# Masks of the diagonal on VectorE, FFN stores on GpSimd's queue, and the last stage's loads asked for earlier and in parts

## The chip, the cores and the metric

The kernel runs on the 8 NeuronCores of one Trainium2 chip, all with the same program. Each core has its own TensorE (matmul), VectorE, ScalarE, GpSimd and SyncE and 16 DMA engines. A transfer is asked for on the queue of SyncE, ScalarE (both hardware queues here) or GpSimd (the software queue). The metric is the device time of the slowest core, in microseconds (us). An engine runs its instructions in order; engines wait for each other by semaphores.

## The reference, cut to what matters

```python
xn  = layernorm(x)                                    # x: 4 x 4096 x 2048
q, k, v = heads(xn @ W + b)                           # 16 heads of 128; rope on q and k
attn = softmax(q @ k.T / sqrt(128), axis=-1)          # over ALL 4096 keys
attn = attn * tril(ones(T, T))                        # mask after the softmax
o   = (attn @ v) @ Wo + bo
h   = square(relu(xn @ ternary(w_fc).T))              # 2048 -> 5120
x   = x + o + h @ ternary(w_proj).T
```

The mask comes after the softmax, so row maxima and sums run over all keys, but only causal tiles need to be kept, rescaled, masked on the diagonal, transposed and multiplied by v.

## The kernel before

Two cores share a batch. A core owns 2048 of the 4096 query rows (every second one) and computes keys and values for all rows. There are three stages.

**First stage** (`sync_first`, `gpsimd_first`, `tensor_first`): x comes in 32 tiles of 128 rows, VectorE and ScalarE normalise one, a DMA transposes it (`xown`, `xoth`), and TensorE makes the values, 128 groups of 16 matmuls. `v_item` sets their order: for the first 8 groups, 4 tiles against the first quarter of Wv and then the same 4 against the second; after that each new tile is used for two groups. VectorE makes the statistics of tile t after it has evacuated groups up to 2(t - 4) + 1 (`vector_first`), so a later tile is behind earlier groups. Then 72 groups of 16 make keys and the first queries.

**Second stage** (`*_second`): 16 heads, 8 units (`u`, 256 query rows, in two halves `vv`) each, and a unit is a window of 8 slots. In slot n TensorE makes score tile n (2 matmuls, 128 x 1024) into one of three PSUM buffers and then a share of background work written out by `windows()`: projections for the next head ("P"), first FFN layer ("F", 160 groups), attention times v ("A", two units in one group). VectorE takes the row maximum of each causal tile, ScalarE the exponential (into `p_big` or `p_sml` for causal tiles), and tile n + 3 needs the exponential of tile n. After a half unit VectorE forms the sum (`row_sum`), rescales its tiles (`scale_tile`), GpSimd multiplies the 128 x 256 elements on the diagonal by the mask (`mask_unit`, one slot later), and SyncE asks for the DMA transpose to `pt_big` or `pt_sml` (two slots later). The next unit but one writes the same `p_*`, so its first exponential waits for that transpose, and so does the "A" group. `slot` tables (`at_slot`, `scale_slots`, `tern_slots`) fix every engine's order. On SyncE's queue stand, in slot order, the transposes (L533), the weight blocks `fcst` (L526), the stores `hT_scr<-h_t` of the FFN's squares (L539), stores of o (L554), and the loads of a head.

**Last stage** (`*_third`): the second FFN layer and the output projection, in four quarters of 512 columns. In the first quarter 8 PSUM banks (row tiles 0 to 7) take 40 blocks of the FFN from `h_q` (`down_blocks`, L1318) and then 16 matmuls each of the output projection (`output_part`, L1305); after that each group `cg` from 8 to 63 is 40 + 16 matmuls in one bank (L1343, L1305). Weights come in strips `wst`, which VectorE turns ternary into `qpr` (`tern_proj`, 20 strips a quarter, L927 and L929). `strips_by(cg)` says how many strips stand ahead of evacuation `cg` (L995): the strips of the second quarter stand between the evacuations 8 to 15, none ahead of evacuation 7. The evacuation adds `x_c`, loaded by GpSimd's queue (L698), to which GpSimd adds the bias (L718). `wo_c` holds a quarter of Wo, loaded by `load_wo` (L689). Slot NTILE (1024) is the end of the score tiles.

## Time and profile before

| | |
|---|---|
| time, median of 3 runs | 3457.81 us (3419.75 to 3585.54) |
| profiled execution | 3399.23 us, span of its slowest core (4) 3397.7 us |
| spans of the cores | 3348.1 to 3397.7 us |
| busy, core 4 | PE 3158.8 (93%), DVE 1943.8 (57%), ACT 1599.4 (47%), POOL 718.7 (21%) |
| DMA | 673.94 MB, mean 198 GB/s |

PE is TensorE, DVE VectorE, ACT ScalarE, POOL GpSimd, SP SyncE; SPq and ACTq are the queues on which SyncE and ScalarE issue. L and a number is a line of the kernel. "a <- b" with an engine or DMA says who ended a wait. PEclk is the granted clock of TensorE as a share of 2.4 GHz.

### The profile page before, as it was taken

What the parts mean: (1) busy time and instruction counts of PE and PEld (TensorE: products, weight loads), DVE (VectorE), ACT (ScalarE), POOL (GpSimd) and SP (SyncE); (2) the same over time, 40 slices, a digit from 0 to 9 for tenths busy, and PEclk for the clock granted to TensorE, in tenths of its full rate; (3) what the DMA queues carried; (4) which work ended last, traced back from release to release, by engine and by line L of the source; (5) the groups of instructions that cost most, each with busy time, mean ns of one, the idle gap of its engine ahead of it and who ended that gap; (6) DMA issues with size and microseconds to landing.
All of it is one profiled execution on the core that took longest, in us unless ns stands there. A gap on an engine that the chain in (4) does not pass through costs nothing.

```text
span 3397.7 us, 49264 instructions; the slowest of 8 cores (3348.1 to 3397.7 us)
## 1 busy us (share of the span) xinstructions
PE 3158.8 (93%) x15322; PEld 1518.3 (45%) x15618; DVE 1943.8 (57%) x3309; ACT 1599.4 (47%) x2884; POOL 718.7 (21%) x947
## 2 busy tenths in 40 slices
PE   4999999998999899999999999999987979999998
PEld 1444444444544444444444544444443434444443
DVE  3553434457777687778877887888754132222200
ACT  2441223337777677777777887878760000000000
POOL 0111111112222222222222222222330221221221
PEclk8999999999999999999999999999998989999999
DMA  9999879967787787788878887777788698788753
GB/s 222 263 249 256 270 247 299 295 186 161 154 164 138 146 164 137 152 169 160 166 136 171 162 179 131 162 167 159 158 179 289 197 289 233 246 251 262 250 192 124
DMA packets 832863, 673.94 MB, mean 198 GB/s; under 512 B 684640, under 2 KB 742112, under 8 KB 813664
## 3 DMA queue, kind: packets, MB, share of 16 engines
q1 hardware_dynamic: 783696, 438.47, 54.0%
q0 software_dynamic: 35952, 116.95, 16.1%
q10 hardware_dynamic: 12960, 115.35, 9.5%
q8 instruction: 133, 2.18, 0.3%
q14 instruction: 122, 1.00, 0.1%
HBM read 447.82 MB, written 71.30 MB: 153 GB/s over the span
## 4 chain that ended last, share of the span: by engine, by line
PE 70%; DMA 13%; DVE 5%; issue 5%; SPq 5%; ACT 1%; POOL 1%; ACTq 0%; DVEq 0%; another core or an unknown queue 0%; POOLq 0%
PE psum L1161 13%; PE psum L1343 12%; PE psum L1247 11%; PE psum L1207 9%; PE psum L1237 8%; PE psum L1182 7%; PE psum L1305 5%; DMA pt_big<-p_big 4%; PE psum L1265 4%; SPq L533 3%; DMA pt_sml<-p_sml 3%; DMA x_c<-xp 3%; DVE negm L860 1%; DMA wst<-wpr 1%; DMA h_q<-hT_scr 1%
## 5 line engine op out<-in xcount | busy, mean ns | idle before, releaser
L1207 PE MATMUL psum<-krot,qrot 128*128 128x512 bf16 x2048 | 617.4, 383 | 76.4 <-ACT p_big L1064 56.3
L1247 PE MATMUL psum<-xown,qfc 128*128 128x512 bf16 x2488 | 628.5, 382 | 4.5 <-issue 0.7
L860 DVE TENSOR_REDUCE negm<-psum 128x1 f32<-128x1024 f32 x384 | 466.8, 1221 | 243.3 <-PE psum L1207 240.3
L1343 PE MATMUL psum<-qpr,h_c 128*128 128x512 bf16 x2195 | 494.5, 381 | 32.9 <-DVE qpr L929 30.5
L1064 ACT ACTIVATE p_big<-psum,negm 128x1024 bf16<-128x1024 f32 x320 | 355.7, 1114 | 177.3 <-DVE negm L860 112.8
L1064 ACT ACTIVATE psum<-psum,mfin 128x1024 f32<-128x1024 f32 x384 | 416.6, 1086 | 20.2 <-PE psum L1207 19.8
L1247 PEld LDWEIGHTS psum<-xown,qfc 128*128 128x128 bf16 x2560 | 251.6, 98 | 305.8 <-issue 8.3
L1343 PEld LDWEIGHTS psum<-qpr,h_c 128*128 128x128 bf16 x2240 | 218.6, 98 | 299.7 <-issue 37.5
L995 DVE TENSOR_TENSOR out_c<-psum,x_c 128x512 f32<-128x512 f32 x64 | 44.2, 691 | 523.5 <-POOL x_c L718 311.2
L1207 PEld LDWEIGHTS psum<-krot,qrot 128*128 128x128 bf16 x2048 | 193.3, 98 | 307.6 <-issue 130.4
L1161 PE MATMUL psum<-wv,xown 128*128 128x512 bf16 x1004 | 226.1, 385 | 47.6 <-DMA xown<-xn_t 46.4
L675 POOL TENSOR_TENSOR h_t<-relu 128x512 bf16<-128x512 f32 x160 | 180.7, 1129 | 362.9 <-ACT relu L1107 358.6
L1237 PE MATMUL psum<-xown,wq_t 128*128 128x512 bf16 x930 | 241.4, 383 | 5.2 <-ACT ke L1086 3.1
L1237 PE MATMUL psum<-xown,wk_t 128*128 128x512 bf16 x902 | 237.7, 385 | 3.9 <-issue 0.9
L1305 PE MATMUL psum<-wo,o_c 128*128 128x512 bf16 x1004 | 230.2, 380 | 1.1
L1041 ACT ACTIVATE pra<-pra 128x1024 f32<-128x1024 f32 x80 | 84.5, 1057 | 295.6 <-DMA pra<-wpr 295.6
L1161 PE MATMUL psum<-wv,xoth 128*128 128x512 bf16 x1004 | 220.4, 379 | 1.1
L1182 PE MATMUL psum<-xoth,wk_t 128*128 128x512 bf16 x1003 | 220.2, 379 | 1.1
L1265 PE MATMUL psum<-pt_big,v_hd 128*128 128x256 bf16 (+1 forms) x1664 | 208.3, 271 | 0.3 <-issue 0.3
L718 POOL TENSOR_TENSOR x_c<-x_c,bo_c 128x512 f32<-128x512 f32 x64 | 84.2, 1316 | 586.8 <-DMA x_c<-xp 533.9
L743 DVE TENSOR_TENSOR vst<-psum,bvq 128x512 bf16<-128x512 f32 x128 | 87.7, 690 | 189.2 <-PE psum L1161 176.7
L642 POOL TENSOR_TENSOR p_big<-p_big,mk_s 128x256 bf16<-128x256 bf16 x128 | 106.2, 830 | 409.5 <-DVE p_big L892 409.5
(105 smaller groups left out, 3834.3 us busy)
## 6 DMA issues: line engine op xcount, KB each, us to landing
h_c<-hT_scr ACTq DMA_DIRECT2D x28, 2560.0 KB, 13.3
fca<-wfc SPq DMA_DIRECT2D x80, 512.0 KB, 6.2
pra<-wpr SPq DMA_DIRECT2D x80, 512.0 KB, 6.5
fcst<-wfc SPq DMA_DIRECT2D x40, 1024.0 KB, 6.3
wst<-wpr SPq DMA_DIRECT2D x80, 512.0 KB, 9.3
x_t<-xp SPq DMA_DIRECT2D x32, 1024.0 KB, 6.5
o_c<-o_scr ACTq DMA_DIRECT2D x32, 1024.0 KB, 17.1
ksw<-ke POOLq DMA_DIRECT2D x192, 128.0 KB, 5.8
```

Of the source, the lines that this page charges most:

```text
L642: g.tensor_tensor(diag[:, :, c0:c0+128], diag[:, :, c0:c0+128], mk2[:], ALU.mult).then_inc(sem["masked"], 1)
L675: g.tensor_tensor(h_t[f % 4][:], relu_t[f % 2][:], relu_t[f % 2][:], ALU.mult).then_inc(sem["sq"], 1)
L860: v.tensor_reduce(negm[:, j, vv, t:t+1], src, axis=ax, op=ALU.max, negate=True).then_inc(sem["smax"], 1)
L1064: s.activation(dst, psum[:, c0:c0+1024], AF.Exp, bias=bias, accum_out=lsum[:, j, vv, t:t+1]).then_inc(sem["exp"], 1)
L1161: ins = t_.matmul(psum[:, bank:bank+512], src[:, cb, i*128:(i+1)*128], wv_b[q][:, cb, :], start=(cb == 0), stop=(cb == NCB-1))
L1182: ins = t_.matmul(psum[:, bank:bank+512], wt[:, cb*128:(cb+1)*128], src[:, cb, col:col+512], start=(cb == 0), stop=(cb == NCB-1))
L1207: ins = t_.matmul(psum[:, c0+b2*512:c0+(b2+1)*512], qrot[h % 2][:, i*128:(i+1)*128], krot[h % 2][:, :, b*256:(b+1)*256], start=True, stop= ...
L1237: ins = t_.matmul(psum[:, bank:bank+512], wt[:, cb*128:(cb+1)*128], xown[:, cb, col:col+512], start=(cb == 0), stop=(cb == NCB-1))
L1247: ins = t_.matmul(psum[:, bank:bank+512], qfc[fb % 2][:, cb*128:(cb+1)*128], xown[:, cb, tc*512:(tc+1)*512], start=(cb == 0), stop=(cb == ...
L1265: ins = t_.matmul(psum[:, b0+c0:b0+256], v_hd[h % 2][:, k*128:(k+1)*128], pt[:, k, c0:256], start=(k == 0), stop=(k == nb-1))
L1305: ins = t_.matmul(psum[:, bank:bank+512], o_t[:, h, c0:c0+128], wo_c[q % 2][:, h, :], start=False, stop=(h == NH-1))
L1343: t_.matmul(psum[:, bank:bank+512], h_c[z % 2][:, fb, c0:c0+128], qpr[q % 2][:, qslot(q, fb), :], start=(fb == 0), stop=False)
```

## The change

Five things, with line numbers of the kernel before. (1) The multiplication with the mask (`mask_unit`, 256 instructions) goes from GpSimd to VectorE, in the slot of the last rescaling; the transposes are asked for one slot after that instead of two. (2) The 160 stores `hT_scr<-h_t` go from SyncE's queue to GpSimd's, and the next `fcst` is asked for two slots later. (3) At the start the values use 6 tiles against the first quarter of Wv before the second, and the second quarter of Wv is asked for in four parts, each behind one more transposed tile. (4) Wo's quarters are asked for in four parts: the first in four windows of the last head, the others between evacuations; `h_q` 0 and 1, `wst` 0 to 3 and the first four `tern_proj` move to earlier slots. (5) In the first quarter of the last stage the output projection's matmuls stand between FFN blocks of 4 instead of behind them all; the banks are complete after the last FFN block.

```diff
 def v_item(gi):
-    if gi < 8:
-        return gi % 4, gi // 4
+    if gi < 12:
+        return gi % 6, gi // 6
...
 def v_pair(s):
-    if s < 4:
-        return s % 2, s // 2
+    if s < 6:
+        return s % 3, s // 3
...
         def sync_second(sy):
-                loads.setdefault(s + 2, []).extend(fb + 1 for fb in fbs if fb + 1 < NFB)
+                loads.setdefault(s + 4, []).extend(fb + 1 for fb in fbs if fb + 1 < NFB)
...
-                for u, v in scaled.get(slot - 2, ()):
+                for u, v in scaled.get(slot - 1, ()):
...
-                for f in h_store.get(slot, ()):
-                    fb, tc = f // 4, f % 4
-                    sy.wait_ge(sem["sq"], f + 1)
-                    sy.dma_start(out=hT_scr[2*tc:2*tc+2, :, fb, :].rearrange("c p n -> p c n"),
-                if slot == NTILE:
+                if slot == NTILE - 32:
+                    load_hq(sy, 0)
+                if slot == NTILE - 24:
+                    load_hq(sy, 1)
+                if slot == NTILE - 8:
                     load_wpr(sy, 0)
                     load_wpr(sy, 1)
-                    load_hq(sy, 0)
-                    load_hq(sy, 1)
-                if slot == NTILE + 9:
+                if slot == NTILE:
                     load_wpr(sy, 2)
                     load_wpr(sy, 3)
+                if slot == NTILE + 3:
                     load_hq(sy, 2)
...
         def gpsimd_first(g):
-            g.wait_ge(sem["xt0"], 16)
-            load_wv(g, 1)
+            for c in range(4):
+                g.wait_ge(sem[f"xt{c % 2}"], 16*(c//2 + 1))
+                load_wv_part(g, 1, c)
...
-        def mask_unit(g, u, vv):
         def gpsimd_second(g):
-                if slot == NTILE - 32:
-                    load_wo(g, 0)
+                if slot >= NTILE - 56 and slot < NTILE - 24 and slot % 8 == 0:
+                    load_wo(g, 0, (slot - NTILE + 56)//8)
...
-                for u, vv in scaled.get(slot - 1, ()):
-                    mask_unit(g, u, vv)
+                for f in h_store.get(slot, ()):
+                    fb, tc = f // 4, f % 4
+                    g.wait_ge(sem["sq"], f + 1)
+                    g.dma_start(out=hT_scr[2*tc:2*tc+2, :, fb, :].rearrange("c p n -> p c n"),
+                                in_=h_t[f % 4][:].rearrange("p (c n) -> p c n", c=2)
+                                ).then_inc(sem[f"hst{f % 4}"], 16)
...
         def gpsimd_third(g):
-                if cg == 9 or (cg % 16 == 4 and 1 <= q < 3):
-                    load_wo(g, q + 1)
+                first = 10 if q == 0 else 5
+                if q < 3 and first <= cg % 16 < first + 4:
+                    load_wo(g, q + 1, cg % 16 - first)
...
+        def mask_unit(v, u, vv):
+            j = ORDER[u % 8]
+            diag = p_unit(j, vv)[:, j*512:(j+1)*512].rearrange("p (s k) -> p s k", s=2)
+            c0 = vv*128
+            v.wait_ge(sem["scaled"], 2*u + vv + 1)
+            v.tensor_tensor(diag[:, :, c0:c0+128], diag[:, :, c0:c0+128], mk2[:],
+                            ALU.mult).then_inc(sem["masked"], 1)
...
         def tern_proj(v, i):
             if i == 20:
-                v.wait_ge(sem["hqd"], NFB//4)
+                v.wait_ge(sem["cg"], 8)
...
         def vector_second(v):
-                if slot in (NTILE + 6, NTILE + 7, NTILE + 11, NTILE + 13):
-                    tern_proj(v, (NTILE + 6, NTILE + 7, NTILE + 11, NTILE + 13).index(slot))
+                if slot in (NTILE - 2, NTILE - 1, NTILE + 5, NTILE + 6):
+                    tern_proj(v, (NTILE - 2, NTILE - 1, NTILE + 5, NTILE + 6).index(slot))
...
+                for u, vv in scaled.get(slot, ()):
+                    mask_unit(v, u, vv)
...
         def scalar_third(s):
-                if c == 5:
+                if c == 4:
                     for b in range(2):
                         s.wait_ge(sem[f"ost{b}"], 16*(NPAIR//2))
-                if c >= 6:
-                    load_oc(s, c - 6)
-                if c == 4:
+                    load_oc(s, 0)
+                if c in (5, 7, 8):
+                    load_oc(s, (5, 7, 8).index(c) + 1)
+                if c == 6:
...
         def down_blocks(t_, fb0, fb1, t0, t1):
-                                    qpr[0][:, qslot(0, fb), :], start=(fb == 0), stop=False)
-                if fb % 4 == 3 and t1 == 8:
+                                    qpr[0][:, qslot(0, fb), :], start=(fb == 0), stop=(fb == NFB-1))
+                    if fb == NFB-1:
+                        ins.then_inc(sem["cg"], 1)
+                if fb % 4 == 3 and fb < NFB-1 and t1 == 8:
...
         def tensor_third(t_):
-            down_blocks(t_, EARLY, NFB, 0, 8)
-            for cg in range(8):
-                t_.wait_ge(sem[f"oq{cg//2}"], 16)
-                output_part(t_, cg, o_c[cg//2], (cg % 2)*128)
+            down_blocks(t_, EARLY, 16, 0, 8)
+            for c in range(4, NFB//4):
+
+                if c in (5, 6, 8, 9):
+                    z = (5, 6, 8, 9).index(c)
+                    t_.wait_ge(sem[f"oq{z}"], 16)
+                    for half in range(2):
+                        output_part(t_, 2*z + half, o_c[z], half*128, False)
+                down_blocks(t_, 4*c, 4*c + 4, 0, 8)
```

SyncE in the second stage, one of the later heads, from the transpose of the unit with 24 blocks on. Before:

```order
L533 DMA_TRANSPOSE pt_big<-p_big 128x24x128 [waits s_masked,s_av]
L554 DMA o_scr<-o_sb_99 128x256 [waits s_oev]
L554 DMA o_scr<-o_sb_99 128x256
L533 DMA_TRANSPOSE pt_big<-p_big 128x24x128 [waits s_masked,s_av]
L533 DMA_TRANSPOSE pt_sml<-p_sml 128x12x128 [waits s_masked,s_av]
L539 DMA hT_scr<-h_t_92 128x2x256 [waits s_sq]
L533 DMA_TRANSPOSE pt_sml<-p_sml 128x12x128 [waits s_masked,s_av]
L539 DMA hT_scr<-h_t_93 128x2x256 [waits s_sq]
L539 DMA hT_scr<-h_t_90 128x2x256 [waits s_sq]
L539 DMA hT_scr<-h_t_91 128x2x256 [waits s_sq]
```

and now:

```order
L532 DMA_TRANSPOSE pt_big<-p_big 128x24x128 [waits s_masked,s_av] x2
L550 DMA o_scr<-o_sb_99 128x256 [waits s_oev]
L550 DMA o_scr<-o_sb_99 128x256
L532 DMA_TRANSPOSE pt_sml<-p_sml 128x12x128 [waits s_masked,s_av] x2
L532 DMA_TRANSPOSE pt_big<-p_big 128x20x128 [waits s_masked,s_av] x2
L550 DMA o_scr<-o_sb_98 128x256 [waits s_oev]
L550 DMA o_scr<-o_sb_98 128x256
```

The stores L539 and their waits for `sq` are gone from between the transposes; the two halves of a unit follow each other.

VectorE in the last head, the end of unit 125 (`p_sml`, rescaled) and the next weight block. Before:

```order
L863 TENSOR_REDUCE negm<-psum 128x1 [waits s_st]
L866 TENSOR_REDUCE mfin<-negm 128x1 [waits s_rmax]
L889 TENSOR_SCALAR p_sml<-p_sml,fac,lrec 128x1024 [waits s_d_lr]
L892 TENSOR_SCALAR p_sml<-p_sml,lrec 128x512
L860 TENSOR_REDUCE negm<-psum 128x1 [waits s_st]
L973 TENSOR_SCALAR qfc_95<-fcst,thr 128x2048 [waits s_fc,s_fg]
L860 TENSOR_REDUCE negm<-psum 128x1 [waits s_st]
```

and now:

```order
L860 TENSOR_REDUCE negm<-psum 128x1 [waits s_st]
L863 TENSOR_REDUCE mfin<-negm 128x1 [waits s_rmax]
L886 TENSOR_SCALAR p_sml<-p_sml,fac,lrec 128x1024 [waits s_d_lr]
L889 TENSOR_SCALAR p_sml<-p_sml,lrec 128x512
L898 TENSOR_TENSOR p_sml<-p_sml,mk_s 128x2x128 [waits s_scaled]
L857 TENSOR_REDUCE negm<-psum 128x1 [waits s_st]
L981 TENSOR_SCALAR qfc_95<-fcst,thr 128x2048 [waits s_fc,s_fg]
L857 TENSOR_REDUCE negm<-psum 128x1 [waits s_st]
```

One instruction more stands between the last rescaling and the next row maximum; it waits for `scaled`, which the instruction ahead of it raises.

TensorE in the first quarter of the last stage, from blocks 12 to 15 on (`h_q` FFN input, `o_c` attention output). Before:

```order
L1318 MATMUL psum<-qpr_108,h_q_114 128x512 x32
L1318 MATMUL psum<-qpr_108,h_q_115 128x512 x32
L1318 MATMUL psum<-qpr_108,h_q_116 128x512 x32
L1318 MATMUL psum<-qpr_108,h_q_114 128x512 x32
L1318 MATMUL psum<-qpr_108,h_q_115 128x512 x32
L1318 MATMUL psum<-qpr_108,h_q_116 128x512 x32
L1318 MATMUL psum<-qpr_108,h_q_114 128x512 x32
L1305 MATMUL psum<-wo_121,o_c_103 128x512 x32
L1305 MATMUL psum<-wo_121,o_c_104 128x512 x32
L1305 MATMUL psum<-wo_121,o_c_105 128x512 x32
L1305 MATMUL psum<-wo_121,o_c_106 128x512 x32
L1343 MATMUL psum<-qpr_108,h_c_101 128x512 x40
```

and now:

```order
L1328 MATMUL psum<-qpr_108,h_q_114 128x512 x32
L1328 MATMUL psum<-qpr_108,h_q_115 128x512 x32
L1314 MATMUL psum<-wo_121,o_c_103 128x512 x32
L1328 MATMUL psum<-qpr_108,h_q_116 128x512 x32
L1314 MATMUL psum<-wo_121,o_c_104 128x512 x32
L1328 MATMUL psum<-qpr_108,h_q_114 128x512 x32
L1328 MATMUL psum<-qpr_108,h_q_115 128x512 x32
L1314 MATMUL psum<-wo_121,o_c_105 128x512 x32
L1328 MATMUL psum<-qpr_108,h_q_116 128x512 x32
L1314 MATMUL psum<-wo_121,o_c_106 128x512 x32
L1328 MATMUL psum<-qpr_108,h_q_114 128x512 x32
L1360 MATMUL psum<-qpr_108,h_c_101 128x512 x40
```

The 128 matmuls on `wo` stood behind all FFN blocks; now they stand in four lots of 32 ahead of blocks 20, 24, 32 and 36.

## Rows read from the trace of the kernel before

**Rows 1.** The page: the chain of waits, shares of the span by engine.

```profile
PE 70%; DMA 13%; DVE 5%; issue 5%; SPq 5%; ACT 1%; POOL 1%; ACTq 0%; DVEq 0%; another core or an unknown queue 0%; POOLq 0%
```

**Rows 2.** Stretches: length, busy of PE, PEld, DVE, ACT, POOL, PEclk, DMA, GB/s.

```profile
0.00:62.00 62.00, 15.36 (x50) 5.93 (x52) 16.59 (x35) 15.26 (x21) 5.40 (x13) 0.85 0.97 229
...
743.00:2540.00 1797.00, 1679.69 (x8638) 849.39 (x8798) 1402.68 (x2581) 1369.15 (x2522) 453.61 (x570) 0.98 0.79 158
2540.00:2645.00 105.00, 79.15 (x353) 35.65 (x358) 38.38 (x37) 0.69 (x1) 5.06 (x5) 0.90 0.83 269
2645.00:2818.00 173.00, 141.83 (x622) 61.66 (x633) 52.98 (x59) 0.00 (x0) 41.87 (x51) 0.89 0.77 240
2818.00:3398.00 580.00, 565.06 (x2579) 257.21 (x2629) 112.28 (x126) 0.00 (x0) 114.63 (x149) 0.99 0.70 224
```

**Rows 3.** Waits, 743 to 2540 us: waiting <- releaser: us, times, longest.

```profile
DVE negm L860 <- PE psum L1207: 240.3, 169, 7.6
...
ACT p_big L1064 <- DMA pt_big<-p_big: 63.0, 24, 7.6
...
PE psum L1207 <- ACT p_big L1064: 56.3, 48, 5.7
...
PE psum L1265 <- DMA pt_sml<-p_sml: 27.0, 7, 11.5
...
PE psum L1207 <- ACT p_sml L1064: 18.6, 21, 2.3
```

**Rows 4.** Waits of SyncE's queue, the same stretch.

```profile
SPq L538 <- POOL h_t L675: 216.6, 71, 7.8
SPq L530 <- POOL p_big L642: 201.7, 79, 14.9
```

**Rows 5.** Groups by line, VectorE, same stretch: count, busy us, mean ns.

```profile
L901 DVE TENSOR_TENSOR ke<-ke,cos_w 128x1024 bf16<-128x1024 bf16 x60 | 42.7, 712 | 0.9 <-DMA ksw<-ke 0.9
...
L879 DVE RECIPROCAL lrec<-lrow 128x1 f32<-128x1 f32 x256 | 42.0, 164 | 27.0 <-DVE lf L875 0.8
...
L892 DVE TENSOR_SCALAR p_sml<-p_sml,lrec 128x1024 bf16<-128x1024 bf16 x64 | 30.8, 481 | 0.0
L892 DVE TENSOR_SCALAR p_sml<-p_sml,lrec 128x512 bf16<-128x512 bf16 x64 | 22.2, 347 | 0.3 <-issue 0.3
```

**Rows 6.** The same view, GpSimd.

```profile
L642 POOL TENSOR_TENSOR p_sml<-p_sml,mk_s 128x256 bf16<-128x256 bf16 x128 | 85.3, 667 | 400.8 <-DVE p_sml L892 400.8
L661 POOL DMA_DIRECT2D ksw<-ke x60 | 33.6, 561 | 172.2 <-ACT ke L1086 101.4 <-ACT ke L1089 59.0 <-issue 11.8
```

**Rows 7.** Timeline of TensorE, last stage: start, us, instructions [idle before].

```profile
2556.18 6.90 PE L1318 MATMUL psum<-qpr,h_q 128*128 128x512 bf16 x24 [10.73 <-DVE qpr L929]
...
2575.93 15.83 PE L1318 MATMUL psum<-qpr,h_q 128*128 128x512 bf16 x63 [4.30 <-DVE qpr L929]
...
2606.26 16.09 PE L1318 MATMUL psum<-qpr,h_q 128*128 128x512 bf16 x63 [6.27 <-DMA h_q<-hT_scr]
...
2644.68 27.79 PE L1305 MATMUL psum<-wo,o_c 128*128 128x512 bf16 x126
```

**Rows 8.** Waits, 2480 to 2850 us.

```profile
PE psum L1343 <- DVE qpr L929: 30.5, 9, 10.3
```

**Rows 9.** Timeline of VectorE: evacuations 0 and 7.

```profile
2648.54 0.69 DVE L995 TENSOR_TENSOR out_c<-psum,x_c 128x512 f32<-128x512 f32 x1 [27.53 <-PE psum L1305]
...
2698.11 0.69 DVE L995 TENSOR_TENSOR out_c<-psum,x_c 128x512 f32<-128x512 f32 x1 [5.70 <-POOL x_c L718]
```

**Rows 10.** Timeline of GpSimd: the bias for evacuation 10.

```profile
2755.28 1.26 POOL L718 TENSOR_TENSOR x_c<-x_c,bo_c 128x512 f32<-128x512 f32 x1 [32.34 <-DMA x_c<-xp]
```

**Rows 11.** Timeline of SyncE's queue: transposes of tiles 1 and 5.

```profile
24.83 19.64 SPq L435 DMA_TRANSPOSE xown<-xn_t  x1
...
73.73 1.91 SPq L435 DMA_TRANSPOSE xown<-xn_t  x1
```

**Rows 12.** Timeline of TensorE at the start.

```profile
61.05 0.59 PE L1161 MATMUL psum<-wv,xown 128*128 128x512 bf16 x1 [2.27 <-DMA xown<-xn_t]
```

More of the change, by code:

```diff
@@ L590, in load_wv, with load_wv_part @@
             for c in range(4):
[L591 to L592 removed]
+                load_wv_part(g, q, c)
+        def load_wv_part(g, q, c):
+            g.dma_start(out=wv_b[q][:, 4*c:4*c+4, :].rearrange("p c n -> p (c n)"),
+                        in_=d["wv"][q, :, c*2048:(c+1)*2048]).then_inc(sem[f"wv{q}{c}"], 16)
         def store_v(g, s):
@@ L676, in gpsimd_second, with load_wo @@
                                     ALU.mult).then_inc(sem["sq"], 1)
[L678 to L690 removed]
+        def load_wo(g, q, c):
+            if c == 0:
+                if q == 0:
+                    g.wait_ge(sem["st"], 64*(NH - 1))
+                    g.wait_ge(sem["pg"], 8*(NH - 1))
+                elif q == 1:
+                    g.wait_ge(sem["fg"], 4*NFB)
+                    g.wait_ge(sem["cg"], 8)
+                    g.wait_ge(sem["ptern"], 20)
+                else:
+                    g.wait_ge(sem["cg"], 16*(q - 1))
+            g.dma_start(out=wo_c[q % 2][:, 4*c:4*c+4, :].rearrange("p h n -> p (h n)"),
+                        in_=d["wo"][q, :, c*2048:(c+1)*2048]).then_inc(sem[f"wo{q % 2}"], 16)
         def load_xc(g, cg):
@@ L935, in vector_second @@
             tern_first, tern_second = tern_slots()
-            sums, scales, _ = scale_slots()
+            sums, scales, scaled = scale_slots()
             v.wait_ge(sem["const"], 48)
@@ L1297, in tensor_second, with output_part @@
                     pass
-        def output_part(t_, cg, o_t, c0):
+        def output_part(t_, cg, o_t, c0, last):
             q = cg // 16
@@ L1305, in output_part @@
                 ins = t_.matmul(psum[:, bank:bank+512], o_t[:, h, c0:c0+128],
-                                wo_c[q % 2][:, h, :], start=False, stop=(h == NH-1))
-            ins.then_inc(sem["cg"], 1)
+                                wo_c[q % 2][:, h, :], start=False, stop=(last and h == NH-1))
+            if last:
+                ins.then_inc(sem["cg"], 1)
         def down_blocks(t_, fb0, fb1, t0, t1):
```

29 lines of the change are left out of this document (3 added, 26 removed).

## The prediction

> **What bounds the kernel now.** I read the stretches first [rows 2]. In the first stage after 62 us and from 2818 us on TensorE is busy almost throughout; what the change can move lies in the first 62 us, in the second stage (743 to 2540 us) and in the first two stretches of the last one. In the second stage TensorE is busy 1679.7 of 1797 us, so it is the bound, with 117 us idle and a mean granted clock of 0.98: it ran part of that time at the lower of its two levels, 1.2 GHz. Two hundredths of 1680 us are 34 us, so each idle us costs about 0.29 us more through the clock. DVE is idle for 394 us, the DMA engines are 0.79 busy.
>
> Next the chain of waits [rows 1]: TensorE holds 70% of it, DMA 13% and SyncE's queue 5%, much more than DVE's 5%. In a stage whose loads are asked for long ahead, transfers on the chain can only be the transposes. The waits say where [rows 3]: TensorE waited 27.0 us straight for `pt_sml`, and 56.3 + 18.6 us for exponentials, while ScalarE had itself waited 63.0 us, 24 times, until a transpose had read `p_big`. Three score buffers absorb part of ScalarE's wait; I put 27 of the 74.9 us down to transposes, a bit over a third. That makes 54 us of TensorE's 117. SyncE's queue [rows 4] stood 201.7 us waiting for GpSimd's masks on `p_big`, as meant, but also 216.6 us for squares whose stores (L539) stand between transposes; a transpose behind such a store is late for a reason that has nothing to do with it.
>
> In the last stage [rows 7] TensorE stops three times in the first quarter for 10.73, 4.30 and 6.27 us, and at the second quarter's weights for 30.5 us in all [rows 8].
>
> **Masks and stores, second stage.** GpSimd loses 256 masks of 0.67 us and gains 160 issues of 0.56 us [rows 6], less work than before, and no engine waits for the stores but the squares four groups later; I cost them at nothing. Their cover is GpSimd's idle time, 1343 of 1797 us [rows 2]. SyncE loses those stores and their 216.6 us of waits. A transpose is asked for one slot (1797/1024 = 1.75 us) earlier, and the mask ahead of it gets 0.3 us shorter: some 2 to 2.5 us. ScalarE's waits average 63.0/24 = 2.6 us, so over half of them should go and the long ones (7.6 and, at TensorE, 11.5 us) shrink. I take 60% of 54, 32 us, with the clock 41 us. The bounds are 0 and 54 (70 with the clock).
>
> DVE gains 256 masks. No row shows one. Rescaling takes 347 ns for 512 and 481 ns for 1024 elements [rows 5], so 0.26 ns an element on a base of 213 ns; the product of two bf16 tiles of 1024 takes 712 ns, so 0.49 ns an element on that base, and 256 elements cost 213 + 125 = 338 ns, between the 164 ns of the smallest operation there and GpSimd's 667 ns. The wait for its own `scaled` costs what L879's wait for its predecessor does, 27.0/256 = 0.1 us. Together 0.44 us, 113 us for 256. What lies behind it is the next row maximum, for it the exponential, and TensorE two or three tiles later. DVE still has 394 us of idle time, 240.3 us of it waiting for scores [rows 3], so most is hidden. DVE's 5% of the chain is 170 us of its 1944 busy (9%); the masks stand in the fullest slots, behind up to four rescalings, so I take twice that share, 18%: 20 us. Bounds: 0 and 113. Second stage: -41 + 20 = **-21 us**.
>
> The Trainium skill (VectorE: DVE Perf Modes, The perf-mode tier table) caps `tensor_tensor` on bf16 at twice the base rate and gives 1224 ns for 2048 elements; an estimate by that page is 0.15 us a mask, 64 us with the waits, and the stage would come to -30 us instead. The rows of this kernel, with their base cost, decide here.
>
> **The start.** Before, TensorE's last stop is for tile 3, at 61.05 us [rows 12], with 125 groups of 3.45 us behind. With six tiles against the first quarter, tile 5 is the sixth item instead of the eleventh. Its statistics stand behind evacuation 3 and its transpose was asked for at 73.73 us [rows 11], 12.7 us after tile 3's group began; the transfer I put at 6 us, an estimate between the 1.91 and 19.64 us that the issues held the queue. So tile 5 is there 18.7 us after tile 3, with 123 groups behind: the stage ends 443 us after tile 3's arrival instead of 431. It gains only if tile 3 comes 12 us earlier. Tile 1's transpose held the queue 19.64 us while four parts of Wv moved; with one part I expect tiles 1 to 3 some 10 us earlier. **+2 us**, bounds -8 (all 19.64) and +12 (nothing).
>
> **The last stage.** From 2540 us to the end of the eighth output part (2644.68 + 27.79 = 2672.5 us) [rows 7] TensorE has 448 matmuls of 0.217 us and 4 us of attention, 101 us of work in 132.5. The first stop (10.73) goes: strips 2 and 3 stood on SyncE's queue behind the last transposes and their `tern_proj` late. The third (6.27) goes: 28 us of output matmuls between the blocks give the transfers time. The second stays, since strip 4 is still behind the last store of o. I take 22 of the 31 us as gained, T0 = 2650 us.
>
> But now evacuation 0 can begin only at T0, not 27 us ahead of group 8. Before, it ran at 2648.54 and evacuation 7 at 2698.11 [rows 9], one every 7 us, because each waits for an `x_c` transfer; the strips of the second quarter stand behind evacuation 7. TensorE did groups 8 to 15 until 2672.5 + 97 = 2769 us, and got through group 16 after 8.6 us of work and about 35 us of stops (30.5 us [rows 8] and the low clock behind them), at 2813 us: 164 us after evacuation 0. That chain on DVE, GpSimd and the queues isn't made shorter by an earlier TensorE. From 2650 it ends at 2814. What shortens it is Wo in four parts: `x_c` of evacuation 10 took over 32 us behind Wo's four loads [rows 10]; I take 10 back, so 2804 us, **-8 us**. The stop at the second quarter grows to some 48 us while those ahead shrink. Bounds: -31 (all 32 us come back and all of T0) and +23 (T0 stays at 2672.5). From 2818 us on nothing moves.
>
> **Sum.** -21 + 2 - 8 = -27 us. Against the profiled execution, 3399.2 us, that is 3372 us. The median of the runs shown is 3457.8, 58.6 us above it, the lowest run 20.5 us above; the forecast for a median is 3457.8 - 27 = **3431 us**.
>
> **The rivals**, all as medians. (a) *Full relief*: with the queue clear, hardly a transpose is waited for, and the masks hide. -70 + 5 in the second stage, -31 in the last, -7 at the start: 3355 us. For it speak the 5% of the chain that SyncE's queue itself holds; against it the single waits of 7.6 and 11.5 us, longer than the lead. (b) *No relief*: the transposes are slow because the DMA engines are busy (0.79), not because they are asked for late. Then 10 us at most come back: -10 + 20 + 2 - 8 = +4, 3462 us. For it speaks DMA's 13% of the chain against 5% for the queue; against it the 216.6 us of foreign waits. The Trainium skill (DMA: Bandwidth & Descriptors, Issuing engines are not separate DMA queues) says that transfers of all issuing engines share the same 16 DMA engines and that spreading them saves only the sequencer's time, which speaks for (b). (c) *The last stage turns worse*: T0 hardly moves and the late evacuations push the second quarter's strips back: +23, and +12 at the start: 3472 us. (d) *VectorE becomes the bound, slower*: each mask delays the next row maximum, ScalarE and TensorE, all 113 us reach the end and no relief comes: +113 + 2 - 8, 3565 us. It decides for slower once some 75 us, two thirds of the masks' time, are on the path and nothing comes back. Against it: 394 us of idle DVE.
>
> **How the numbers follow.** Forecast 0.40, (a) 0.22, (b) 0.20, (c) 0.08, (d) 0.10. The range leaves out (d) and the best half of (a): 3350 to 3495 us, which also covers the scatter of medians. 2% is 69 us, about what a measurement of this kernel tells from no change. Faster by more: most of (a) and a tail of the forecast, 0.26; slower by more: (d) and a little of (c), 0.12; within: 0.62.
>
> **What would show it.** The queue's waits for squares gone and the transposes' waits at ScalarE and TensorE down to a half or less; masks on DVE at 0.3 to 0.35 us and TensorE's idle before L1207 by DVE not up by more than 20 us; tile 3 near 50 us and the first stage ending within 5 us of 743; T0 near 2650 relative to a second stage of 1797, and a stop ahead of the second quarter that is longer than 30.5 us. Wrong would be: transposes as late as before (b), DVE's idle time for scores collapsing (d).

## The result, and the profile after

The changed kernel takes 3433.64 us (median of 20 runs), the kernel before 3419.52 beside it: a ratio of 1.0048 with a 95% interval of 1.0025 to 1.0071, so some 16 us slower. The forecast was 27 us faster. Its range of 3350 to 3495 us holds the time, but the sign is wrong, and the sum has to be taken apart. That the forecast median, 3431 us, lies 3 us from the measured one is luck: 27 us were taken off the median of three runs, 3457.81 us, and twenty runs of the same kernel have 3419.52.

The first view is the set of stage borders, read on every core from the first and last matmul of each stage's line, as a mean over the eight cores; T0, as in the prediction, is the start of group 8, the first behind the eight banks. It is worked out from the traces and used for all kernels below. In some executions the cores of one die or of both run longer at a lower clock; the ratios leave these out, and where the traced execution is one (e6, e15, e16), the four cores of the other die are read.

| us, mean of 8 cores | first stage | second stage | first down matmul to T0 | T0 to the end | last matmul |
|---|---|---|---|---|---|
| before | 745.4 | 1773.1 | 129.3 | 715.0 | 3362.8 |
| changed | 755.5 | 1790.0 | 110.3 | 735.4 | 3391.2 |
| difference | +10.1 | +16.9 | -19.0 | +20.4 | +28.4 |
| forecast | +2 | -21 | -8, both together | | -27 |

The table sets one traced execution of each beside the other (3399.23 and 3424.48 us), 25 us apart where the ratio says 16, so some 10 us in it are the scatter of single executions.

The stretches of the changed kernel's slowest core (length; busy PE, PEld, DVE, ACT, POOL; PEclk; DMA share; GB/s) answer to [rows 2]:

```profile
0.00:62.00 62.00, 16.99 (x48) 5.99 (x48) 16.59 (x35) 15.70 (x21) 4.08 (x11) 0.86 1.00 202
...
754.00:2559.00 1805.00, 1689.91 (x8800) 846.38 (x8799) 1460.65 (x2840) 1366.94 (x2522) 384.67 (x472) 0.98 0.79 159
2559.00:2673.00 114.00, 103.99 (x488) 47.68 (x487) 35.79 (x37) 0.69 (x1) 6.46 (x8) 0.97 0.73 231
2673.00:2843.00 170.00, 117.48 (x503) 48.59 (x502) 52.33 (x56) 0.00 (x0) 39.87 (x51) 0.81 0.79 243
```

TensorE works 104 of the 114 us ahead of T0 (the gain), and then only 117 of 170 us, at a mean clock of 0.81 (the loss). The waits of the second stage answer to [rows 3, 4]; the stores `hT_scr` are now GpSimd's, and the wait of SyncE's queue for squares is gone:

```profile
DVE negm L857 <- PE psum L1216: 178.6, 120, 8.6
ACT p_big L1072 <- DVE negm L857: 162.7, 169, 6.7
...
PE psum L1216 <- ACT p_big L1072: 67.8, 56, 9.9
```
```profile
SPq L529 <- DVE p_big L898: 483.3, 85, 14.6
SPq L529 <- DVE p_sml L898: 150.6, 82, 4.0
SPq L524 <- DVE qfc L985: 120.6, 19, 9.3
```

Two readings offer themselves for the 17 us: ScalarE waits 162.7 us for row maxima (mean of the cores 115 before, 160 after), which the masks on VectorE would explain, and TensorE waits longer for exponentials into `p_big` (41 before, 64 after). The runs tell them apart; the first turns out to cost nothing on balance.

### The profile page after: what moved, and what is told of

Its sections match the earlier page's. It is cut to its first block, busy times and chain, and to the rows that moved or that the text cites. A ratio compares the mean times of both kernels' runs of the same rounds, so it can differ in the third digit from the quotient of the medians.

```text
span 3422.6 us, 49559 instructions; the slowest of 8 cores (3373.4 to 3422.6 us)
## 1 busy us (share of the span) xinstructions
PE 3180.2 (93%) x15618; PEld 1514.9 (44%) x15618; DVE 2008.3 (59%) x3565; ACT 1597.0 (47%) x2884; POOL 651.6 (19%) x851
## 4 chain that ended last, share of the span: by engine, by line
PE 66%; DMA 16%; DVE 6%; SPq 5%; issue 5%; ACT 1%; ACTq 0%; POOL 0%; DVEq 0%; POOLq 0%
PE psum L1170 13%; PE psum L1256 12%; PE psum L1360 12%; PE psum L1216 9%; PE psum L1246 8%; PE psum L1314 5%; PE psum L1274 4%; DMA fca<-wfc 4%; SPq L532 3%; DMA pt_sml<-p_sml 3%; DMA pt_big<-p_big 2%; DMA wst<-wpr 2%; DVE negm L857 2%; DMA x_c<-xp 2%; DMA h_q<-hT_scr 1%
## 5 line engine op out<-in xcount | busy, mean ns | idle before, releaser
L1360 PE MATMUL psum<-qpr,h_c 128*128 128x512 bf16 x2240 | 500.5, 382 | 52.5 <-DVE qpr L935 52.5
L1072 ACT ACTIVATE p_big<-psum,negm 128x1024 bf16<-128x1024 f32 x320 | 356.4, 1116 | 210.5 <-DVE negm L857 162.7
L1246 PE MATMUL psum<-xown,wk_t 128*128 128x512 bf16 x960 | 249.4, 387 | 0.0
L747 DVE TENSOR_REDUCE fcr<-fca 128x1 f32<-128x1024 f32 x80 | 97.3, 1217 | 167.4 <-DMA fca<-wfc 167.4
```

The costliest lines, as they stand in the source:

```text
L1072: s.activation(dst, psum[:, c0:c0+1024], AF.Exp, bias=bias, accum_out=lsum[:, j, vv, t:t+1]).then_inc(sem["exp"], 1)
L1246: ins = t_.matmul(psum[:, bank:bank+512], wt[:, cb*128:(cb+1)*128], xown[:, cb, col:col+512], start=(cb == 0), stop=(cb == NCB-1))
L1360: t_.matmul(psum[:, bank:bank+512], h_c[z % 2][:, fb, c0:c0+128], qpr[q % 2][:, qslot(q, fb), :], start=(fb == 0), stop=False)
```

## The experiments

All kernels are put together from the two versions, so each edit is one piece of the diff above. "Before" with one part added comes first.

**One part at a time.** (e1) the start, (e2) masks on VectorE with the transposes one slot behind, (e3) the stores on GpSimd with the loads of the FFN's weights four slots behind, (e4) the last stage.

> The kernel before with the change at the start alone (values of six tiles first, the second quarter of Wv in parts behind tiles). Theory, the order: tile 5 stands sixth in the order and its chain, not the transfers, sets when TensorE runs through. The first stage ends 8 to 12 us later than before (745.4 us, mean of the cores), the second stage and the last keep their lengths within 5 us, and the time is 8 to 12 us longer. Rival, the start pays itself back: what is late at the start lets the later transfers arrive, the second stage is shorter by as much, and the time is the same within 3 us.

> The kernel before with the masks on VectorE and the transposes one slot behind the rescaling alone; stores, start and last stage as before. Theory, masks: they hold up the row maxima, so ScalarE waits some 45 us more for negm and the second stage is 10 to 20 us longer than before (1773 us, mean of the cores); its start and the last stage stay. Rival, the stores: masks and earlier transposes are worth 10 us or more of relief (second stage at 1763 us or less), and the 17 us of the changed kernel come from the stores on GpSimd's queue or the later loads of the third matrix.

> The kernel before with the FFN stores on GpSimd's queue and the loads of the FFN's ternary weights four slots behind instead of two, alone; masks stay on GpSimd, transposes two slots behind. Theory, masks at fault: this part is free of cost, the second stage is 1773 us or up to 10 us shorter since transposes no longer stand behind the squares. Rival, the stores: the issues on GpSimd delay its masks and squares or the weights come late, and the second stage is 15 us or more longer.

> The kernel before with the change of the last stage alone (early loads, output parts between the blocks of the down projection, Wo in parts). Theory, a chain that isn't TensorE's: from the first down matmul to the first group of the second half it takes 110 us instead of 129, from there to the end 735 us instead of 715, and the time is within 5 us of before. Rival: the 20 us behind came from what the other parts left late in the second stage (the state of the queues at its end); with the second stage as before the rest takes 715 us and the time is 15 to 20 us shorter.

| us, mean of 8 cores | first stage | second | to T0 | T0 to end | ratio to before (95%) |
|---|---|---|---|---|---|
| e1 start | 754.9 | 1771.3 | 129.2 | 713.5 | 1.0036 (0.9989 to 1.0083) |
| e2 masks, transposes | 744.5 | 1788.3 | 129.7 | 713.0 | none |
| e3 stores, loads | 744.6 | 1841.8 | 133.5 | 714.1 | 1.0195 (1.0149 to 1.0241) |
| e4 last stage | 746.0 | 1770.3 | 109.5 | 733.9 | 0.9999 (0.9965 to 1.0033) |

Each part stays in its stage: the untouched second stages scatter between 1769 and 1778 us over all runs, the untouched first stages between 743 and 748. Each length here is that of one execution, so a difference of 5 us says little. The start costs 9.5 us and nothing pays it back; its time, 12 us longer, is not clear of the scatter. The last stage gives 20 us and takes 19. Both theories held there. In the second stage the parts don't add up: +15 and +69 alone, +17 together. With GpSimd's masks behind the stores in one queue, the masks and so the transposes come late: ScalarE waits 84 us for `pt_big` in e3 and 42 before, TensorE 42 us for `pt_sml` and 25 before (means of the cores). With the masks gone that price goes too (e15, below). So a part of the stores' cost depends on the masks, and what is left had to be split further.

**The last stage, split.** (e5) early loads and Wo in parts without the interleaving. (e6) e4 with the second quarter's strips moved ahead:

```
 def strips_by(cg):
-    return 20 + max(0, cg - 7)*5//2 if cg < 16 else ...
+    return min(40, 28 + cg) if cg < 16 else ...
 # tern_proj: the waits for the end of the down projection
-            if i == 20:
+            if i == 32:
```

> The kernel before with the early loads of the last stage and Wo in parts alone; the eight output parts stand behind the whole down projection, as before. Theory, interleaving: evacuations 0 to 7 run again 27 us ahead of the first group of the second half, so the way from there to the end is back at 715 us or less (mean of the cores), while the way from the first down matmul to it keeps about half of the gain (115 to 122 us instead of 129); the time is 5 to 12 us shorter than before. Rival, Wo in parts: its four transfers between those of x_c slow the evacuations whatever the order, and T0 to the end stays near 734 us.

> The kernel before with the whole change of the last stage, and the ternary strips of the second quarter moved ahead: 8 of the 20 before evacuation 0, then one before each evacuation. Theory, the chain of strips behind evacuation 7 holds the second quarter up: with it away TensorE's stops at that quarter's first group go (50 us, and the lower clock behind them), the way from T0 to the end is 675 to 695 us instead of 734, the way to T0 stays near 110 us or rises by up to 8 for the added transfers, and the time is 35 to 55 us shorter than before. Rival, the transfers: strips and x_c share engines that are full already, the strips only push the loads of h and o back, T0 comes 10 us or more later and T0 to the end stays over 715 us: no change in all.

e5: 117.9 us to T0 and 716.4 behind it, 3389.07 us in its one execution beside 3407.9 and 3422.4 for before. The parts of Wo are innocent, the interleaving costs the 18 us behind T0. e6 (ratio 0.9873, 0.9793 to 0.9953): 109 to 110 us to T0 and 703 to 708 behind it (706.1 in the mean), against 736.3 for the same four cores of e4. The theory of the strips' chain held, short of the size I gave it (675 to 695). The timelines show why. Changed kernel, VectorE (start, us, what; idle time before it in brackets), evacuations 0 to 2, 7 and the first strip of the second quarter:

```profile
2671.47 1.29 DVE L1003 TENSOR_TENSOR out_c<-psum,x_c 128x512 f32<-128x512 f32 x2 [43.42 <-PE psum L1328]
2689.56 0.69 DVE L1003 TENSOR_TENSOR out_c<-psum,x_c 128x512 f32<-128x512 f32 x1 [16.80 <-POOL x_c L715]
...
2736.30 0.69 DVE L1003 TENSOR_TENSOR out_c<-psum,x_c 128x512 f32<-128x512 f32 x1 [12.12 <-POOL x_c L715]
2737.11 0.75 DVE L933 TENSOR_SCALAR qpr<-wst,thr 128x1024 bf16<-128x1024 f32 x1
```

and TensorE, the longest and the last of its 15 stops at group 16, 52.5 us together:

```profile
2791.50 1.01 PE L1360 MATMUL psum<-qpr,h_c 128*128 128x512 bf16 x2 [16.69 <-DVE qpr L935]
...
2837.43 1.01 PE L1360 MATMUL psum<-qpr,h_c 128*128 128x512 bf16 x2 [3.49 <-DVE qpr L935]
```

VectorE idles 43 us for the first evacuation while the strips need nothing that the down projection holds: the first twelve go into memory that was free since the last transpose was read. What holds them is the program order, behind evacuation 7, and a wait for the end of the down projection at strip 20 that only strips from 32 on need. In e6 the same place on core 1 has two stops left, one for the last strip, one for Wo:

```profile
2750.71 1.01 PE L1369 MATMUL psum<-qpr,h_c 128*128 128x512 bf16 x2 [14.29 <-DVE qpr L946]
2765.95 5.72 PE L1323 MATMUL psum<-wo,o_c 128*128 128x512 bf16 x16 [14.23 <-DMA wo<-wo]
```

**The second stage, split.** (e7) e2 with `scaled.get(slot - 2)` for the transposes, as before. (e8) e3 with `s + 2` for the loads.

> The kernel before with the masks on VectorE, the transposes still two slots behind the rescaling. Theory, VectorE: the masks' cost stands at the row maxima and has nothing to do with the transposes; ScalarE's wait for negm is again near 164 us and the second stage is 15 to 25 us longer than 1773 us, as late transposes add to it. Rival: the earlier transposes cost, since they take the DMA engines from others or stand ahead of other loads on SyncE's queue; then the second stage is back at 1773 us or less.

> The kernel before with the FFN stores on GpSimd's queue alone; the FFN's ternary weights are loaded two slots behind, as before. Theory, the masks stand behind the stores on GpSimd: the second stage is 50 to 75 us longer than 1773 us, as with both. Rival, the later loads of the weights were at fault: it is within 15 us of 1773.

e7: 1768.3 us. The masks on VectorE cost nothing on balance; my theory fell. ScalarE's wait for `negm` is as long there (156 us) as in the changed kernel (160), and little of it reaches TensorE: its waits for exponentials grow from 60.5 to 68.8 us, while its wait for `pt_sml` falls from 25.2 to 14.0 (means of the cores), for the masks are ready sooner (SyncE's queue waits 148 us for those on `p_big`, and 195 before). e2 against e7 says that the earlier slot costs 20 us. e8: 1820.6 us, so of e3's 69 us the later loads are 21, the stores ahead of GpSimd's masks 48.

**The start, split,** and (e11) the changed kernel with the slot alone undone.

> The kernel before with the values' order of six tiles alone; the second quarter of Wv is loaded whole behind the first transpose, as before. Theory, the order: it alone costs what the change at the start costs or more; the first stage ends at 755 us or later (mean of the cores; 745.4 before). Rival, the parts of Wv: they slow the later transposes, the order is innocent, and the first stage ends at 748 us or sooner.

> The kernel before with the second quarter of Wv in parts, each behind a transpose, alone; the order of the values as before. Theory, the order: the parts themselves cost nothing and bring tiles 1 to 3 some 5 to 10 us sooner, the first stage ends at 740 to 746 us. Rival, the parts: with four tiles in the first rows the second quarter is needed sooner, TensorE waits for it, and the first stage ends at 752 us or later.

> The changed kernel with one thing undone: the transposes are asked for two slots behind the rescaling again; masks stay on VectorE, the stores on GpSimd's queue. Theory, the transposes' slot: it was the 17 us that the second stage lost, masks and stores are free together, and the second stage is 1766 to 1776 us (mean of the cores; 1790 in the changed kernel); start and last stage as in the changed kernel. Rival, the masks: they hold VectorE up by 60 us of work wherever the transposes stand, and the second stage stays at 1785 us or more.

e9: first stage 759.6 us, as the theory had it; e10: 751.2, near the rival's number, and TensorE does wait 4.7 us for Wv there. No expectation had both costing: the order 14 us, the parts 6 (hardly clear of the scatter), together 9.5. e11: 1809.2 us, the wrong way: my second theory, the slot, fell as well. In the changed kernel the earlier slot is worth 19 us, in e2 it cost 20. What differed were the stores' queue and the loads' place.

**The loads' place.** (e13) the changed kernel, (e14) e7, (e15) e7 with the stores on GpSimd:

```
 # e13: -    loads.setdefault(s + 4, [])...      e14: the reverse
 #      +    loads.setdefault(s + 2, [])...
```

> The changed kernel with one thing undone: the loads of the FFN's ternary weights stand two slots behind their product instead of four. Theory, the loads' place: the 1 MB load lands between the transposes of a crowded place, ScalarE's stop of 15 us there goes, and the second stage is 1768 to 1778 us (mean of the cores; 1790 in the changed kernel). Rival, the queue's order in general: with the stores gone from SyncE's queue the long stop comes at another load, and the stage stays at 1785 us or more.

> Masks on VectorE, transposes two slots behind, stores on SyncE's queue, and the loads of the FFN's ternary weights four slots behind instead of two: beside the run without that last edit (second stage 1768 us). Theory, the loads' place: the stage is 1783 to 1795 us, with a stop of ScalarE of over 10 us behind a load. Rival, the stores: without them on GpSimd's queue the loads' place is free, and the stage is within 5 us of 1768.

> Masks on VectorE, transposes and loads two slots behind, and the FFN stores on GpSimd's queue: beside the run with the stores on SyncE's queue (second stage 1768 us). Theory, the loads' place: the stores cost nothing once no mask stands behind them, and the stage is within 6 us of 1768. Rival, the stores: their issues and transfers cost what is left of the difference to the changed kernel with late transposes (1809 us), 20 us or more.

| second stage, us | loads at s + 2 | loads at s + 4 |
|---|---|---|
| stores SyncE, transposes -2 | 1768.3 (e7) | 1804.6 (e14) |
| stores SyncE, transposes -1 | 1788.3 (e2) | |
| stores GpSimd, transposes -2 | 1769.9 (e15; e7's same four cores 1773.3) | 1809.2 (e11; same four cores 1807.0) |
| stores GpSimd, transposes -1 | 1763.1 (e13) | 1790.0 (changed) |

All have the masks on VectorE. Loads two slots later cost 36, 37 and 27 us, whatever the rest, and 21 with the masks on GpSimd (e3, e8). e15 is the least sure of these: two of its four cores lost some 35 us in the first stage. With the loads back the stage takes 1763.1, 1765.7 and 1756.9 us in the three kernels that have all the rest (e13, e17, e18), some 11 us less than before; half of that, between e7 and these, is due to stores and slot together. The weights themselves are not late: no core has VectorE waiting for `fcst` in any of these kernels. The trace shows where the time goes. Changed kernel, SyncE's queue and then ScalarE, core 1; the second and third lines of ScalarE are its stops in two other heads:

```profile
2041.69 3.74 SPq L532 DMA_TRANSPOSE pt_big<-p_big  x1
2045.53 0.58 SPq L525 DMA_DIRECT2D fcst<-wfc  x1
2046.27 12.37 SPq L532 DMA_TRANSPOSE pt_big<-p_big  x1
2058.74 1.94 SPq L550 DMA_DIRECT2D o_scr<-o_sb  x2
2060.83 13.31 SPq L532 DMA_TRANSPOSE pt_sml<-p_sml  x2
```
```profile
2073.00 1.11 ACT L1072 ACTIVATE p_big<-psum,negm 128x1024 bf16<-128x1024 f32 x1 [15.12 <-DMA pt_big<-p_big]
...
973.78 1.11 ACT L1072 ACTIVATE p_big<-psum,negm 128x1024 bf16<-128x1024 f32 x1 [7.83 <-DMA pt_big<-p_big]
...
1733.29 1.11 ACT L1072 ACTIVATE p_big<-psum,negm 128x1024 bf16<-128x1024 f32 x1 [9.79 <-DMA pt_big<-p_big]
```

e13, same queue, same place, same core:

```profile
2044.81 0.34 SPq L525 DMA_DIRECT2D fcst<-wfc  x1
2046.70 9.58 SPq L532 DMA_TRANSPOSE pt_big<-p_big  x2
2056.38 2.07 SPq L550 DMA_DIRECT2D o_scr<-o_sb  x2
2058.60 6.37 SPq L532 DMA_TRANSPOSE pt_sml<-p_sml  x2
```

With the load ahead of a pair of transposes, the two hold the queue for 9.58 us; with it between them, the second alone holds it 12.37 us. GpSimd issues the exchanges of K's halves and a 512 KB weight at 2048.5 to 2049.6 us in the changed kernel, three us behind the 1 MB load, and at 2053.5 to 2054.6 in e13, nearly nine behind it. Every core of the changed kernel has this stop, of 6 to 15 us, and one of 5 to 13 us at the same place of two other heads, near 975 and 1740 us, with the same order of load, transposes and exchanges (read on core 1): 27 us together in the mean. e13's core 1 has no stop over 3.3 us for `pt_big` in the whole stage, and e14's core 1 has three of 8.75, 9.61 and 14.72 us at these places. The stop of 15.12 us passes on: TensorE idles 13.43 us. Over the stage (means of the cores) ScalarE's wait for `pt_big` is 45.5 us in the changed kernel and 15.8 in e13, TensorE's for exponentials 85.7 and 61.2, and the clock 0.98 against 0.99. So the 27 us are shown to hang on the loads' place, and to come by way of these stops. That the meeting of the transfers makes the transposes slow is read from these rows; the number of bytes that meet there was not varied. And it takes more than a load within a pair: in e13 one falls so at 1279.44 us, the exchanges 3.7 us behind it, and ScalarE stops for no more than this:

```profile
1298.71 1.11 ACT L1072 ACTIVATE p_big<-psum,negm 128x1024 bf16<-128x1024 f32 x1 [3.25 <-DMA pt_big<-p_big]
```

**Versions that gain.** (e12) masks on VectorE with transposes at -2, start and stores as before, and the last stage with `28 + cg*3//2` strips ahead and Wo's second quarter from evacuation 4 on. (e16) the same, with the strips of the later quarters within eleven evacuations. (e17) e13's second stage, before's start, e16's last stage. (e18) e13 again, timed.

> Masks on VectorE with the transposes two slots behind, start and stores as in the kernel before, the last stage of the change with the strips of the second quarter spread from before evacuation 0 to evacuation 8 (28 + 3*cg/2 strips ready before evacuation cg) and the second quarter of Wo asked for from evacuation 4 on. Theory, the chain of strips: T0 to the end 680 to 690 us (706 with the strips one by one), to T0 110 us, second stage 1768 us: 45 to 55 us shorter than before, in time too. Rival, the transfers: Wo and strips together overload the DMA engines behind T0, x_c comes late, and T0 to the end stays at 700 us or more: 30 us shorter than before or less.

> As the version with the strips from before evacuation 0 on (T0 to the end 710 us, 3336 us for the end of the mean core), and the strips of the third and fourth quarters in the first eleven evacuations of the quarter before, instead of spread over all of it. Theory, the chain of strips, again: the four stops at the third quarter's first group (23 us) go, with the lower clock behind them, T0 to the end is 683 to 690 us, and the time is 50 to 65 us shorter than before. Rival, the transfers: strips, x_c and h_c in a shorter time run into one another, T0 to the end stays over 700 us, and the time is 30 to 45 us shorter.

> The changed kernel with the three repairs together: the start as before, the loads of the FFN's ternary weights two slots behind again, and the strips of the later quarters and the second quarter of Wo spread as in the best version so far. Theory, the parts add up: first stage 745 us, second stage 1763 us, to T0 109 us, T0 to the end 685 us (means of the cores), 3302 us for the end of the mean core, and a time 60 to 70 us shorter than before. Rival, transposes and stores help only as long as nothing else changes: the second stage comes out at 1770 us or more, as with the stores on SyncE's queue, and the time is at most 58 us shorter.

> The changed kernel with the loads of the FFN's ternary weights two slots behind again, timed. Theory, the loads' place: its second stage is 1763 us again (within 5 us; 1790 in the changed kernel) and it is 5 to 20 us faster than the changed kernel, that is the same as before or up to 10 us faster. Rival, chance: the second stage is back at 1775 us or more and the time is, like the changed kernel's, 10 us or more above before.

e12: 710.3 us behind T0 (3364.9 and 3376.2 us in two executions), with stops of 13.3, 4.3, 4.7 and 1.0 us at the third quarter's first group: the chain had moved to the next quarter. The rival's number, but not its reason. e16 took those away: 685.3 us, ratio 0.9815 (0.9735 to 0.9894). e17: 744.8, 1765.7, 110.0, 681.1, last matmul 3301.6, ratio **0.9797 (0.9767 to 0.9827)**, 3334.5 against 3409.0 us: 1.7 to 2.3% faster than the kernel before, and the end of the mean core is where the parts add up to (3302 expected). Through the last stage TensorE has hardly a stop left; all of over 1 us, from the first down matmul to the end of core 1:

```profile
2544.61 3.61 PE L1328 MATMUL psum<-qpr,h_q 128*128 128x512 bf16 x16 [1.23 <-DVE o_sb L961]
2553.92 22.74 PE L1328 MATMUL psum<-qpr,h_q 128*128 128x512 bf16 x96 [5.70 <-DVE qpr L935]
...
2737.72 8.79 PE L1360 MATMUL psum<-qpr,h_c 128*128 128x512 bf16 x40 [1.57 <-DVE out_c L1003]
2751.03 8.79 PE L1360 MATMUL psum<-qpr,h_c 128*128 128x512 bf16 x40 [1.06 <-DVE out_c L1003]
```

e18 has a second stage of 1756.9 us, so e13's is no chance; its time stays unclear (3390.1 and 3421.9 us).

## Why the prediction was wrong, step by step

Between the forecast of -27 us and the +28 of the mean core lie 55 us: 27 from the loads, 11 from a relief that came too small, 8 from the start and 9 from the last stage.

- **Second stage, -21 forecast, +17 measured.** The failed step is one that the sum left out: the diff asks for the FFN's loads two slots later, and the prediction has no term for it. It costs 27 us in the changed kernel (e13). It is no issue cost; in three heads it puts a 1 MB transfer between two transposes, where others start as well. What the sum did price comes to -10 us (1763.1 against 1773.1), where -21 was forecast. This step alone would not have saved the forecast: with the loads back (e13) the mean core ends at 3363.4 us, as before (3362.8).
- **Relief of the transposes (-32, with the clock -41).** Half of the mechanism was right: ScalarE's wait for `pt_big` falls from 42 to 16 us once the loads are back. But the term was too large. It was read on the core with the longest wait (63.0 us, where the mean core has 42), and what the transposes gave ScalarE the row maxima took: in e13 its waits for transposes are 34 us shorter than before and those for row maxima (`negm` and `mfin`) 33 longer (means of the cores), and TensorE's waits for exponentials stay where they were (60.5 before, 61.2 in e13). Only its wait for `pt_sml` fell, from 25 to 17 us. And the gain from the slot depends on the stores' queue: with the stores left on SyncE's queue the earlier slot costs 20 us (e2), and TensorE waits 31 us for `pt_sml` there and 14 in e7. Why the slot turns round with the stores' queue is not settled.
- **Masks (+20, at 338 ns each).** They take 293 ns on `p_big` and 448 on `p_sml` (why they differ stands at the end), and their own wait is 13.4 us for 128, 0.1 us each, as costed. The path share was wrong: 0 us on balance, not 20 (e7). The estimate of 0.15 us, worked out from the Trainium skill (VectorE: DVE Perf Modes, The perf-mode tier table), falls: it shortened that page's time for 2048 elements in proportion, though the page counts a fixed part in it. Here too a base cost stays when the tile shrinks (481 ns for 1024 elements and 347 for 512 in [rows 5], 293 for the 256 of a mask), as the prediction argued. Rows of this run:

```profile
L898 DVE TENSOR_TENSOR p_sml<-p_sml,mk_s 128x256 bf16<-128x256 bf16 x128 | 57.3, 448 | 13.4
```
- **Stores at nothing.** Right within the scatter (e15 against e7), and right only because the masks left GpSimd: with them, 48 us (e8).
- **Start (+2, bounds -8 to +12), measured +10.** Tile 1 came 7.8 us earlier (41.70 us, where TensorE began with it at 49.52 before, first line below), near the 10 said, but tiles 2 and 3 did not: TensorE still waits for tile 3 to 63.09 us (61.05 in [rows 12]). Tile 3's transpose held the queue 12.09 us where it was 5.37 before; it is 10.06 and 10.14 us in the other two runs with Wv in parts (e1, e10) and 6.78 in e9, with Wv whole, so the remaining parts of Wv are the likely reason. Tile 5 came 15.6 us behind tile 3, near the 18.7 costed.

```profile
49.52 9.26 PE L1161 MATMUL psum<-wv,xown 128*128 128x512 bf16 x32 [17.65 <-DMA xown<-xn_t]
...
41.70 5.53 PE L1170 MATMUL psum<-wv,xown 128*128 128x512 bf16 x16 [8.48 <-DMA xown<-xn_t]
...
63.09 3.61 PE L1170 MATMUL psum<-wv,xown 128*128 128x512 bf16 x16 [2.27 <-DMA xown<-xn_t]
69.94 5.07 PE L1170 MATMUL psum<-wv,xown 128*128 128x512 bf16 x16 [3.23 <-DMA xown<-xn_t]
78.67 3.83 PE L1170 MATMUL psum<-wv,xown 128*128 128x512 bf16 x11 [3.66 <-DMA xown<-xn_t]
```
- **Last stage (-8), measured +1.** T0 19 us earlier (22 forecast): right, and so was the warning that the chain from evacuation 0 would keep it. The mis-sized term is that chain: forecast 154 us, it took 171.5 (2671.47 to 2843). Evacuations 0 to 7 took 65 us instead of the 49.6 of [rows 9], and Wo in parts gave nothing back: behind its four parts stand waits for `x_c` of 13.2, 10.4, 10.1 and 5.5 us instead of one of 32. Why the first evacuations slowed was not tested. The stops ahead of the second quarter grew to 52.5 us, near the 48 said.
- **The rivals.** (b), no relief, had the sign and was 10 us or so off in size (+4 us forecast, some 16 measured), but not for its reason: relief was there once the loads stood back. The page that spoke for it (the Trainium skill, DMA: Bandwidth & Descriptors, Issuing engines are not separate DMA queues) says that transfers from all queues share the same engines. e15 against e7 agrees with it, 3 us between the two queues on the same cores, and so do the transposes of SyncE's queue that are slow beside transfers from GpSimd's. (c) had the start's price and the strips pushed back, but T0 did move. (d) was nowhere near: 60 us more of VectorE cost nothing on balance.

## What to carry over

Price every row of a diff that moves a transfer, even by two slots: here the one left out outweighed those that were costed. A wait that grows is no cost until something behind it is late (in e7 ScalarE waits 41 us more for `negm`, and TensorE 8 us more for exponentials), while stops of 5 to 15 us in three places where transfers meet made 27 us. A wait that shrinks is no gain either if another on the same engine takes its place. When a stage ahead is made faster, look in the program order of the next chain for work that stands behind a wait it does not need; moving it took 30 us off the way behind T0 (e4 to e6), and 54 once it was done for every quarter and Wo's second quarter was asked for sooner (735.4 to 681.1, the changed kernel to e17).

## What was unexpected of the hardware

VectorE had 95 us of masks more (128 of 448 ns and 128 of 293) and its busy time in the second stage grew by only 60 (1401.5 to 1461.2, mean of the cores). Other instructions of it changed their length. Before and changed, the same lines of one core (4), and two of the changed kernel alone:

```profile
L875 DVE SCALAR_TENSOR_TENSOR lf<-lsum,fac 128x4 f32<-128x4 f32 x256 | 71.9, 281 | 4.4 <-ACT psum L1064 1.7 <-issue 1.1
```
```profile
L872 DVE SCALAR_TENSOR_TENSOR lf<-lsum,fac 128x4 f32<-128x4 f32 x256 | 43.0, 168 | 4.5 <-ACT fac L1075 3.0
...
L889 DVE TENSOR_SCALAR p_sml<-p_sml,lrec 128x1024 bf16<-128x1024 bf16 x64 | 37.5, 586 | 0.0
...
L898 DVE TENSOR_TENSOR p_big<-p_big,mk_s 128x256 bf16<-128x256 bf16 x128 | 37.5, 293 | 13.7 <-DVE p_big L889 0.5
```

That is 29 us less of tiny products, and the 320 rescalings of `p_big` fell from 595 to 556 ns, 13 us more; but those of `p_sml` rose (481 ns in [rows 5] to 586), 12 us with the short ones. In e3, where GpSimd keeps the masks, the products are 284 ns and the rescalings of `p_big` 594; in e7, e13 and e15 169 to 176 and 554 to 560.

A mean hides what happens, so I set each instruction beside what GpSimd does at the same time. A tiny product takes 158 ns in the mean when no instruction of GpSimd overlaps it. Before, 66 of 256 are overlapped, 59 of them by a square `h_t` and not by a mask, and these 59 take 641 ns; now 16 are. Of the masks on `p_sml` 101 of 128 take 293 ns, as all on `p_big` do; the other 27 overlap a square and take 974. The same holds for the rescalings of `p_sml`: none was overlapped before, 28 of 128 are now. It is mainly the rescalings of `p_big` that the masks themselves overlapped (78 of 320, at 679 ns against 538 alone). Added up in this way, some 28 of the 42 us that VectorE got back came from the squares, which now fall beside other instructions of it, and 14 from the masks.

This fits the Trainium skill (SBUF — State Buffer, Who interferes with whom), by which VectorE and GpSimd share a pair of ports and one blocks the other for the length of an instruction. When work leaves GpSimd, look at what the rest of its work then runs beside: here the gain (42 us) and the loss (12 us) were both of that kind.
